# Mean of the rows from the split halves, and stages of two chunks' tails moved, in a masked attention kernel on one core

## What was changed

The mean is taken from `hi` and `lo`: the stationary operand is two f16 columns per block, the halves of SPLIT_SCALE over `f` (so that the scaling of the rows is taken back), and the moving operand is a block of `hi` or `lo` of 128 columns; two rows of 128 sums come out, which ScalarE copies and one small f32 product adds up and turns into a column. VectorE computes the two f16 columns after the first tile's masks. Stages 0 and 1 of chunks 2 and 3 stand one tile earlier, stages 7 and 8 of chunk 2 two tiles earlier; on ScalarE phase 6 of chunk 2 stands before phase 0 of chunk 3, and phase 7 of chunk 3 before phase 0 of chunk 4 and phase 8 before phase 1.

```diff
--- before.py
+++ after.py
@@ -87,15 +87,15 @@
 
 
 AFTER_TILE |= {
-    (3, 1): [(2, 0)], (3, 2): [(2, 1)], (4, 1): [(3, 0)], (4, 2): [(3, 1)], (4, 4): [(2, 7)], (4, 5): [(2, 8)],
+    (3, 0): [(2, 0)], (3, 1): [(2, 1)], (4, 0): [(3, 0)], (4, 1): [(3, 1)], (4, 2): [(2, 7)], (4, 3): [(2, 8)],
     (4, 7): [(4, 0), (4, 1), (4, 2), (4, 3), (4, 4), (3, 7), (3, 8), (4, 5), (4, 6), (4, 7), (4, 8)]}
 
 
 
 
 SCALAR_ORDER = [(c, phase) for c in range(2) for phase in PHASES]
-SCALAR_ORDER += [(2, phase) for phase in range(6)] + [(3, 0), (2, 6), (3, 1), (2, 7), (3, 2), (2, 8)]
-SCALAR_ORDER += [(3, 3), (3, 4), (3, 5), (3, 6), (4, 0), (3, 7), (4, 1), (3, 8), (4, 2)]
+SCALAR_ORDER += [(2, phase) for phase in range(7)] + [(3, 0), (2, 7), (3, 1), (2, 8), (3, 2)]
+SCALAR_ORDER += [(3, 3), (3, 4), (3, 5), (3, 6), (3, 7), (4, 0), (3, 8), (4, 1), (4, 2)]
 SCALAR_ORDER += [(4, phase) for phase in range(3, 9)]
 
 
@@ -165,6 +165,10 @@
         pair_e = prep(2 * NB).rearrange("p (a b) -> p a b", a=2)
         pair_r = prep(2 * NB).rearrange("p (a b) -> p a b", a=2)
         w_bf = sb("w_bf", [P, NB], bf16)
+        inv_f = sb("inv_f", [P, NB], f32)
+        inv_parts = sb("inv_parts", [P, NB, 2], f16)
+        hm_rows = sb("hm_rows", [2, P], f32)
+        ones_col = sb("ones_col", [2, 1], f32)
         tmm = prep(2)
         span = sb("span", [P, 2], f32)
         shift = prep(1)
@@ -251,6 +255,10 @@
         half_copied = sem("half_copied")
         mm_done = sem("mm_done")
         hsum_done = sem("hsum_done")
+        inv_step = sem("inv_step")
+        inv_ready = sem("inv_ready")
+        rows_done = sem("rows_done")
+        rows_copied = sem("rows_copied")
         span_done = sem("span_done")
         hmean_done = sem("hmean_done")
         mean_ready = sem("mean_ready")
@@ -653,6 +661,7 @@
                               base=0, pattern=[[-1, P]], channel_multiplier=1).then_inc(ident_done, 1)
             eng.memset(ones_row[:, :], 1.0).then_inc(const_done, 1)
             eng.memset(lift_row[:, :], -SHIFT).then_inc(const_done, 1)
+            eng.memset(ones_col[:, :], 1.0).then_inc(const_done, 1)
 
 
             def load(tile):
@@ -852,6 +861,17 @@
 
             for k in range(WT):
                 mask_tile(0, k)
+                if k == 0:
+
+                    eng.tensor_scalar(out=inv_f[:, :], in0=c["f"][:, :], scalar1=1.0, scalar2=1.0 / SPLIT_SCALE,
+                                      op0=ALU.max, op1=ALU.mult).then_inc(inv_step, 1)
+                    eng.wait_ge(inv_step, 1)
+                    eng.reciprocal(inv_f[:, :], inv_f[:, :]).then_inc(inv_step, 1)
+                    eng.wait_ge(inv_step, 2)
+                    eng.tensor_copy(inv_parts[:, :, 0], inv_f[:, :]).then_inc(inv_step, 1)
+                    eng.wait_ge(inv_step, 3)
+                    eng.tensor_tensor(inv_parts[:, :, 1], inv_f[:, :], inv_parts[:, :, 0],
+                                      op=ALU.subtract).then_inc(inv_ready, 1)
                 if k == 1:
                     eng.wait_ge(min_all, 1)
                     eng.tensor_reduce(out=span[:, 0:1], in_=Z[:, 0, 0, :], axis=AX.X,
@@ -1016,8 +1036,11 @@
                 ins.then_inc(hi_done, 1)
 
 
+            eng.wait_ge(rows_done, 1)
+            eng.activation(hm_rows[:, :], spare[0:2, 0:P], ACT.Copy).then_inc(rows_copied, 1)
             eng.wait_ge(hsum_done, 1)
-            eng.activation(hmean[:, :], spare[:, 0:1], ACT.Copy, scale=MEAN_WEIGHT / N).then_inc(hmean_done, 1)
+            eng.activation(hmean[:, :], misc[:, 0:1], ACT.Copy,
+                           scale=MEAN_WEIGHT / (N * SPLIT_SCALE)).then_inc(hmean_done, 1)
             eng.wait_ge(hmean_done, 1)
             eng.activation(hmean[0:1, :], ident[0:1, 0:1], ACT.Copy, scale=MEAN_WEIGHT).then_inc(mean_ready, 1)
             eng.wait_ge(mean_ready, 1)
@@ -1103,14 +1126,11 @@
             nc.tensor.matmul(Z[:, 0, 0, :], tmm[:, 1:2].to_broadcast([P, P]), ident[:, :], start=True,
                              stop=True).then_inc(min_all, 1)
 
-            def mean_products(first, last):
-
-                for b in range(first, last):
-                    ins = nc.tensor.matmul(spare[:, 0:1], H[:, b, :], col["gr"][:, b:b + 1],
-                                           start=(b == 0), stop=(b == NB - 1))
-                if last == NB:
-                    ins.then_inc(hsum_done, 1)
-
+            def mean_product(part, b):
+
+
+                return nc.tensor.matmul(spare[0:2, 0:P], inv_parts[:, b, :], part[:, b, :], start=(part is hi and b == 0),
+                                        stop=(part is lo and b == NB - 1))
 
             def part_products(c_i, k, part, j):
 
@@ -1129,15 +1149,26 @@
                 eng.wait_ge(hi_done, k + 1)
                 for j in range(2):
                     part_products(0, k, hi, j)
+                    if k == 0 and j == 0:
+                        eng.wait_ge(inv_ready, 1)
+                    mean_product(hi, 2 * k + j)
                 eng.wait_ge(lo_done, k + 1)
                 for j in range(2):
                     ins = part_products(0, k, lo, j)
-                ins.then_inc(mm_done, 1)
-                mean_products(2 * k, 2 * k + 2)
+                    if j == 1:
+                        ins.then_inc(mm_done, 1)
+                    mean = mean_product(lo, 2 * k + j)
+            mean.then_inc(rows_done, 1)
 
             for c_i in range(1, CHUNKS - 1):
                 before = c_i - 1
                 for k in range(COUNT[c_i]):
+                    if (c_i, k) == (1, 1):
+
+                        eng.wait_ge(const_done, 3)
+                        eng.wait_ge(rows_copied, 1)
+                        nc.tensor.matmul(misc[:, 0:1], hm_rows[:, :], ones_col[:, :], start=True,
+                                         stop=True).then_inc(hsum_done, 1)
                     if k == (1 if c_i < 3 else 0):
                         tail_tensor(eng, CHUNK[before], OFFSET[before], main[before])
                     eng.wait_ge(masked, TILE0[c_i] + k + 1)
```

## The computation

```python
h_in = logmap0(proj(expmap0(tmp, c), c), c)       # from the normalized rows of x, 4096 x 128
h = h_in @ W_att                                  # 4096 x 128
e = h @ a_att[:F_] + (h @ a_att[F_:]).T           # row term + column term
att = jnp.where(adj > 0, e, MASK_FILL)            # adj: 4096 x 4096, int32
att = jax.nn.softmax(att, axis=1)
h_prime = att @ h
emb = proj(jax.nn.elu(h_prime), c)
out = expmap0(jax.nn.sigmoid(logmap0(emb, c)), c)
return x + out
```

## The kernel as it stood

| | |
|---|---|
| time, median of 3 | 185.76 us (185.66 to 185.78) |
| the profiled execution | 185.87 us, its span 184.0 us |
| granted TensorE clock, mean | 0.941 |
| PE / DVE / ACT / POOL busy | 148.8 / 129.3 / 85.6 / 60.0 us (81 / 70 / 47 / 33%) |
| DMA | 38.07 MB moved, 207 GB/s on average |

### Profiler output for the unedited kernel

One profiled execution on the slowest core, in us unless ns is written; L12 is line 12 of the kernel. 1 busy time (PEld: TensorE's weight loads), 2 busy tenths in 40 slices (PEclk: granted clock), 3 DMA queues, 4 the chain that ended last, 5 costly groups with the idle time before them and its releaser, 6 DMA issues.

```text
span 184.0 us, 2821 instructions
## 1 busy us (share of the span) xinstructions
PE 148.8 (81%) x833; PEld 89.6 (49%) x844; DVE 129.3 (70%) x491; ACT 85.6 (47%) x344; POOL 60.0 (33%) x122
## 2 busy tenths in 40 slices
PE   0489999029999999999999999999989988888100
PEld 0379998024555655554444454444443437666000
DVE  0799994769999740079918859944979547696764
ACT  2147998239800000245692054594055288328470
POOL 4496000004888621004432623460000500760500
PEclk9999999855999999999999999999999999999755
DMA  4999999999999999999999999999999999994711
GB/s 129 328 270 213 216 214 210 213 213 213 214 216 213 214 213 214 215 213 214 212 216 212 215 215 214 214 215 214 212 213 215 212 213 216 209 204 92 309 57 59
DMA packets 11392, 38.07 MB, mean 207 GB/s; under 512 B 1264, under 2 KB 2160, under 8 KB 11376
## 3 DMA queue, kind: packets, MB, share of 16 engines
q0 software_dynamic: 9792, 33.56, 91.4%
q1 hardware_dynamic: 1440, 4.19, 6.2%
q10 hardware_dynamic: 144, 0.13, 0.3%
HBM read 69.34 MB, written 2.10 MB: 388 GB/s over the span
## 4 chain that ended last, share of the span: by engine, by line
PE 45%; DMA 27%; DVE 15%; ACT 9%; issue 3%; DVEq 0%; ACTq 0%
PE acc L1122 32%; DMA raw<-in_adj_t_dram 24%; PE spare L1109 3%; DMA xs<-in_x_dram 3%; DVE masks L843 3%; ACT acc L956 2%; PE Z L1071 2%; PE acc L1071 2%; PE acc L1157 2%; DVE masks L705 2%; PE acc L1062 2%; ACT E L570 1%; DVE z L713 1%; PE Z L1054 1%; ACT split L965 1%
## 5 line engine op out<-in xcount | busy, mean ns | idle before, releaser
L1122 PE MATMUL acc<-masks,split 128*128 128x512 bf16 x437 | 101.6, 384 | 4.3 <-DVE masks L843 3.6
L843 DVE TENSOR_SCALAR masks<-raw,w_bf 128x1024 bf16<-128x1024 bf16 (+1 forms) x160 | 59.9, 430 | 17.1 <-DMA raw<-in_adj_t_dram 13.4
L1122 PEld LDWEIGHTS acc<-masks,split 128*128 128x128 f16 x448 | 44.0, 102 | 54.2 <-DVE masks L843 6.0
L659 POOL DMA_DIRECT2D raw<-in_adj_t_dram x62 | 43.9, 729 | 73.5 <-DVE masks L843 65.7
L570 ACT ACTIVATE E<-y 128x127 f32<-128x127 f32 x59 | 17.3, 296 | 9.5 <-DVE y L402 9.4
L1157 PE MATMUL acc<-masks,split 128*128 128x256 bf16 x128 | 15.0, 273 | 1.6 <-DVE masks L843 1.5
L1157 PEld LDWEIGHTS acc<-masks,split 128*128 128x128 f16 x128 | 12.0, 98 | 4.4 <-DVE masks L843 3.0
L1020 ACT ACTIVATE hmean<-spare 128x1 f32<-128x1 f32 x1 | 0.2, 171 | 27.3 <-PE spare L1109 27.3
L386 DVE RECIPROCAL s_rden<-Z 128x4 f32<-128x4 f32 (+1 forms) x10 | 1.7, 172 | 14.0 <-PE Z L644 14.0
L1109 PEld LDWEIGHTS spare<-c_gr,H 128*128 128x128 f32 x64 | 10.2, 200 | 2.5 <-issue 0.3
L570 ACT ACTIVATION_READ_ACCUMULATOR E<-y 128x1 f32 x59 | 11.1, 188 | 0.0
(11 more groups left out here) (160 smaller groups left out, 163.5 us busy)
## 6 DMA issues: line engine op xcount, KB each, us to landing
raw<-in_adj_t_dram POOLq DMA_DIRECT2D x62, 512.0 KB, 33.2
xs<-in_x_dram SPq DMA_DIRECT2D x4, 512.0 KB, 7.4
out_dram<-xs SPq DMA_DIRECT2D x3, 512.0 KB, 3.6
raw<-in_adj_t_dram POOLq DMA_DIRECT2D x2, 256.0 KB, 45.6
raw<-in_adj_t_dram POOLq DMA_DIRECT2D x4, 128.0 KB, 46.3
out_dram<-xs SPq DMA_DIRECT2D x1, 256.0 KB, 2.0
out_dram<-xs SPq DMA_DIRECT2D x2, 128.0 KB, 1.8
masks<-in_weights_dram ACTq DMA_DIRECT2D x1, 128.5 KB, 5.2
```

The source lines that it names most:

```text
L659: eng.dma_start(raw[:, tile % SLOTS, :], adj_t[tile]).then_inc(raw_in[tile % SLOTS], 16)
L843: ins = eng.tensor_scalar(out=by_block(masks, tile % MASKS, c_i)[:, j, :], in0=by_block(raw, tile % SLOTS, c_i)[:, j, :], scalar1=0.0, sca ...
L1122: ins = nc.tensor.matmul(sums[c_i][:, I], part[:, b, :], m[:, I], start=(part is hi and b == 0), stop=(part is lo and b == NB - 1))
```

## Expected

It took the adjacency matrix's stream, not TensorE, as the bound where the products change: 185.76 - 0.2 (backlog) - 0.05 (chunk 3's tail) = 185.5 us, range 185.0 to 186.1; chances 0.33 faster, 0.54 same, 0.13 slower.

## On the chip

The edit cost 11.8% of the run time.

| | before | after |
|---|---|---|
| time, median of 6 each | 185.72 us (185.66 to 185.80) | 207.70 us (206.25 to 208.80) |
| span of the profiled execution | 184.0 us | 207.0 us |
| granted TensorE clock, mean | 0.941 | 0.923 |
| PE / DVE / ACT / POOL busy | 148.8 / 129.3 / 85.6 / 60.0 us | 161.8 / 128.8 / 86.1 / 68.2 us |

The changed kernel is slower: the ratio to before is 1.1178, with a 95% interval of 1.1151 to 1.1206.

What follows compares the result with a forecast made beforehand.

Steps and rivals of the forecast that it cites:

- priced these products by their moving columns alone: First chunk, TensorE: 64 new f16 products of 128 columns at 0.06 to 0.09 us each, from 0.115 us for 256 columns.
- 8.4 us of f32 mean products: First chunk, TensorE: the change removes 8.4 us of f32 mean products, and their weight loads.
- 4 to 6 us of new ones: First chunk, TensorE: the 64 added f16 mean products cost 4 to 6 us in all.
- a net gain of 5 to 9 us: First chunk: TensorE drops 5 to 9 us of work, if as much time again goes with the weight loads.
- Worth nothing at the end, as the stream sets it: First chunk: less TensorE work only lets it catch up earlier with the adjacency matrix's stream; worth 0 at the end.
- a backlog of 0.2 us before the last tiles: Last chunk: with chunk 2's second rows earlier, the last products end near 169.4 instead of 169.58; counted as 0.2 us gained.
- The way to the other side that it named: VectorE asks for chunk 2's factor near 157 us, before GpSimd has it; masks slip 2 to 3 us; 186.5 us.
- a gain of 0.05 us: Before the last tail: part of chunk 3's tail leaves ScalarE and GpSimd earlier; 0.05 us allowed.
- chunk 2's tail coming forward by a few us: After the first chunk's saving, chunk 2's last sum and tail come a few us earlier and feed the earlier stages.

## Review

### Why the prediction was wrong

The prediction was 185.5 us (185.0 to 186.1), with no change as the likeliest case; the kernel took 207.70 us, 11.8% more than before (185.72).

**The main cause: a stationary operand of two columns.** With the new mean products alone, the tails in their old order, the kernel took 202.44 us against 185.83; with the tails moved alone it took 190.32. With the same mean products on a stationary operand of 128 columns and the old order it took 185.74, the time of before. So the width of the operand is what the 16.6 us hang on. The prediction had priced these products by their moving columns alone. With two columns the weight load starts together with its product, not under the one before; the next product starts 0.15 us later, behind a weight load of its own, although the mean product has 128 columns where the 512-column ones take 0.219 us each. One mean product costs 0.246 us with two columns and about 0.05 us with 128. The Trainium skill's page "TensorE: Matmul & The Clock Gate", section "Weight-path perf modes — Fast Weight Load (FWL) and DoubleRow", says: "FWL is on when the number of weights is 128 and the input dtype is not FP32". The two operands stand on the two sides of that rule, but the records don't show it as the cause: the narrow load is even shorter (79 ns against 98), and what differs is when it starts. The same page, in "Architectural detail: the array is 16× 32×32, not 1× 128×128", says that TensorE's queue can pull weight loads ahead of products in flight; here this is seen for 128 columns (0.21 us ahead) and not for 2. Why it isn't done for 2 stays open.

**The term that was mis-sized.** The prediction took 8.4 us of f32 mean products and much of their weight loads off TensorE and put 4 to 6 us of new ones on, a net gain of 5 to 9 us. Its own terms don't give that: 8.4 us and as much again for the weight loads, less 4 to 6, is 10.8 to 12.8. It read the removed cost from busy times, which count pipelined products that overlap. The spacing of tiles in the kernel before says less:

```profile
54.02 1.89 PE L1122 MATMUL acc<-masks,split 128*128 128x512 bf16 x8
55.75 0.50 PE L1109 MATMUL spare<-c_gr,H 128*128 128x1 f32 x4
56.11 1.89 PE L1122 MATMUL acc<-masks,split 128*128 128x512 bf16 x8
```

A tile takes 2.09 us, and its eight 512-column products 8 x 0.219 = 1.75. So the old mean products cost 0.34 us a tile, 5.4 us in all. The new ones cost 64 x 0.246 = 15.7 us. The sign was wrong: 10.3 us more, where 5 to 9 less were expected. The estimate scaled a 256-column product of 0.115 us down by columns; those products all had 128-column stationary operands.

**"Worth nothing at the end, as the stream sets it" doesn't hold for added time, and wasn't tested for saved time.** The prediction said that a change of TensorE's work in the first chunk only lets it catch up with the stream earlier. But TensorE had been over 99% busy from 80 to 130 us, so added time had no slack to go into: the sums of chunk 2 (the third) were copied 13.9 us later. Of that, 12.0 us are there when tile (1, 0) starts (89.01 us against 76.98). 1.4 of these were present before the first product (43.00 against 41.63). Two other runs with the same mean products began at 41.88 and 42.03, so most of the 1.4 isn't from the change; the rest, 10.7, is close to the 10.3 above. Another 1.9 us come from the last product of the mean, which turns its two rows into a column, and ScalarE's copies (tile (1, 1) starts at 93.72 against 79.79): that product stands behind tile (1, 0)'s products on TensorE, and the copy of chunk 0's sums waits for its result. The prediction left this step out. With the mean products made cheap it used up what they saved: tile (1, 0) started 1.9 us earlier than before, tile (1, 1) at 79.75 against 79.79, and the kernel took 185.74 us. So that kernel says nothing on whether time saved on TensorE would be lost to the stream.

**The rest of the mean products' loss comes back through VectorE and GpSimd.** When TensorE lets go, VectorE finds seven tiles landed and makes their 28 masks in one run of 7.43 us, from 154.62 to 162.05. A GpSimd operation that takes 0.27 us in the kernel before started inside that run and took 5.52 us, ending at 162.19. With VectorE made to pause after 12 masks, the same operation took 1.32 us and the kernel 204.52 instead of 207.70 us. The Trainium skill's page "SBUF — State Buffer", section "SBUF: two separate sides", describes a port pair that VectorE and GpSimd share as an exclusive lock, when VectorE's operation runs in a two-port mode or reads two SBUF operands, the loser blocked for the whole instruction. The trace agrees with the blocking, and shows more of it: it lasted over a row of instructions of 0.27 us each. No record shows whether the masks run in such a mode. ScalarE's phases behind GpSimd, and the copy of chunk 3's sums behind those, then held TensorE for 6.86 us. This needs no moved tails: with the new mean products alone the operation took 5.52 us too, and TensorE waited 6.12 us.

**The moved tails were a loss, not a gain of 0.2 us.** The prediction counted on removing a backlog of 0.2 us before the last tiles. Moved alone, the tails cost 4.5 us (190.32 against 185.83); on top of the new mean products they cost 5.3 (207.70 against 202.44), and with the mean products made cheap 6.9 (192.65 against 185.74). The way to the other side that it named, VectorE waiting for chunk 2's factor from GpSimd (186.5 us), isn't what happened: with the tails moved alone that factor was there before VectorE asked. It missed the copies: ScalarE squared chunk 2's rows before it copied chunk 3's sums, for which TensorE waited 3.15 us, and the last sums were copied 4.5 us late behind chunk 3's phases, for which the prediction had counted a gain of 0.05 us. Those phases waited for a GpSimd operation that took 4.45 us with the tails moved alone, 5.24 in the changed kernel and 0.21 with just ScalarE's order new; it ran beside the last of VectorE's moved stages and the masks made in one go behind it. It also rested on chunk 2's tail coming forward by a few us; with the old mean products it couldn't, and VectorE, sent to ask one tile earlier, only waited (2.31 us instead of 0.99 with just ScalarE's order new). ScalarE's order alone cost 0.95 us (186.69 against 185.74).

### What to carry to other kernels

Read the price of a product from the spacing of starts in a steady stretch, not from its busy time, and take a price only for the same width of the stationary operand: here two columns cost five times what 128 did, so it paid to load 126 columns that nobody reads. Slack against a stream has two sides, and each needs its own check: a stage that is full until late passes on what is added to it, whatever a saving there may be worth. Before counting a saving, look for what stands between it and the next chunk: here one product and a copy took all of it. In engines that work in order, keep the copy of a finished sum, which TensorE waits for, ahead of everything else, and don't ask for a sum before the masks that bridge the wait are made.

### What the runs showed of the hardware

- A product with a stationary operand of 128 x 2 f16 and 128 moving columns cost 0.246 us among 512-column products, one with 128 x 128 about 0.05 us, at a granted clock of 1.00 (2.4 GHz) in both.
- A small GpSimd operation can be held until an unbroken run of VectorE operations ends. The same operation took 5.52 us beside a run of 7.43 us, 2.36 beside one of 4.28, 1.32 when the run was cut at 3.23, and 0.27 in the kernel before. Each time it ended 0.12 to 0.14 us after VectorE's run did (162.19 against 162.05, 145.74 against 145.62, 157.45 against 157.31, 143.01 against 142.88).
- Something like it may show in small: in the trace of the kernel before, a GpSimd operation that takes 0.20 us with the tails moved alone took 0.83 us at 157.40, beside two VectorE operations with two SBUF operands from 157.41 to 158.17:

```profile
157.40 0.83 POOL L534 TENSOR_SCALAR s_fix<-s_near 128x8 f32<-128x8 f32 x1
157.41 0.76 DVE L402 SCALAR_TENSOR_TENSOR y<-E,y 128x256 f32<-128x256 f32 x2
```
